# A four-layer graph network: nodes counted through two 56-wide one-hots, and twelve of sixteen tiles of the third layer looked up on TensorE

**Profile.** One profiled execution on the slowest core, in us unless ns is written; L12 is line 12 of the kernel. 1 busy time (PEld: TensorE's weight loads), 2 busy tenths in 40 slices (PEclk: granted clock), 3 DMA queues, 4 the chain that ended last, 5 costly groups with the idle time before them and its releaser, 6 DMA issues.

```text
span 3865.1 us, 51005 instructions
## 1 busy us (share of the span) xinstructions
PE 2873.6 (74%) x14338; PEld 2288.6 (59%) x14338; DVE 2726.1 (71%) x5687; ACT 982.6 (25%) x1768; POOL 2629.7 (68%) x2755
## 2 busy tenths in 40 slices
PE   6927888898888822888888886666627878788883
PEld 6915666666666612777777774433315667667662
DVE  7857777777777737988878775666524777777764
ACT  0002222222222201655655551000001111121110
POOL 0067777777777546777777774777743777777774
PEclk9997888788888856999989897888857989898896
DMA  3030111101111013111111112333301122212111
GB/s 103 0 97 8 8 21 8 21 8 21 8 8 21 6 24 97 20 20 20 20 20 18 20 15 43 79 78 75 76 18 28 29 44 30 43 32 44 42 30 23
DMA packets 153960, 128.25 MB, mean 33 GB/s; under 512 B 67713, under 2 KB 135947, under 8 KB 150722
## 3 DMA queue, kind: packets, MB, share of 16 engines
q1 hardware_dynamic: 72578, 99.91, 9.8%
q0 software_dynamic: 81344, 27.91, 7.9%
HBM read 97.62 MB, written 30.02 MB: 33 GB/s over the span
## 4 chain that ended last, share of the span: by engine, by line
POOL 49%; issue 23%; PE 9%; DMA 9%; DVE 8%; POOLq 1%; DVEq 1%; ACT 0%; ACTq 0%; SPq 0%
POOL gat L567 44%; DMA gat<-table,istage 6%; PE p_pair L1659 4%; POOL last_rows L619 2%; DMA gat<-table2f,istage 2%; POOL istage L558 2%; POOL starts L609 1%; PE p_pick L1937 1%; PE p_pair L1891 1%; DVE wide L1349 1%; DVE wide L1338 1%; DVE m L1548 1%; DVE stat_m L1301 1%; DVE stat_m L974 0%; DVE ab L1541 0%
## 5 line engine op out<-in xcount | busy, mean ns | idle before, releaser
L567 POOL DMA_INDIRECT gat<-table,istage x2050 | 2068.4, 1009 | 659.8 <-issue 566.1
L1633 PE MATMUL p_acc<-onehot,stat_m 128*112 128x448 bf16 x4000 | 1037.9, 427 | 178.7 <-DVEq L1398 133.6
L1633 PEld LDWEIGHTS p_acc<-onehot,stat_m 128*112 128x112 bf16 (+1 forms) x4000 | 948.2, 306 | 253.4 <-issue 173.5
L956 DVE TENSOR_SCALAR onehot<-iota_lo,lstage 128x448 bf16<-128x448 f16 x1200 | 416.0, 360 | 36.3 <-PE p_acc L1633 36.3
L567 POOL DMA_INDIRECT gat<-table2f,istage x350 | 346.6, 990 | 115.3 <-issue 94.0
L736 ACT ACTIVATE hid<-p_pair,b1c 128x512 f32<-128x512 f32 x200 | 137.6, 688 | 675.1 <-PE p_pair L1871 675.1
L1745 PE MATMUL p_pair<-stat_m,tabs 112*112 112x512 f16 x800 | 244.2, 467 | 45.3 <-DVE stat_m L1301 45.3
L1891 PE MATMUL p_pair<-w2t,hid 128*128 128x256 f32 x800 | 223.1, 429 | 1.8 <-DVEq L1547 1.8
L609 POOL DMA_INDIRECT starts<-rows,first_edge x56 | 58.6, 1046 | 239.0 <-DVEq L1272 207.4
L1312 DVE SCALAR_TENSOR_TENSOR prod<-onehot,row_high,p_pair 112x1024 f16<-112x1024 f16 x100 | 127.6, 1276 | 130.0 <-PE p_e L1759 74.9
L1937 PE MATMUL p_pick<-stat_m,tabs 112*112 112x384 f16 x400 | 108.8, 435 | 147.6 <-DVE stat_m L1301 147.6
(11 more groups left out here) (286 smaller groups left out, 4593.5 us busy)
## 6 DMA issues: line engine op xcount, KB each, us to landing
gat<-table,istage POOLq DMA_INDIRECT x2050, 2.4
onehot<-digits_t SPq DMA_DIRECT2D x50, 504.0 KB, 4.7
running<-wide SPq DMA_DIRECT2D x15, 1280.0 KB
stat_m<-starts SPq DMA_DIRECT2D x10, 1600.0 KB, 6.4
packed<-digits_t SPq DMA_DIRECT2D x50, 224.0 KB, 4.1
onehot<-digits_t SPq DMA_DIRECT2D x50, 168.0 KB, 4.1
starts<-wide SPq DMA_DIRECT2D x1, 8000.0 KB, 23.5
ea<-in_edge_attr_dram SPq DMA_DIRECT2D x50, 125.0 KB
```

Of the source, the lines that this page charges most:

```text
L567: pool.indirect_dma_start(row(s, t, d), None, table, bass.IndirectOffsetOnAxis(istage[:, s, d, t:t + 1], 0)).then_inc(s_gat[n][s], 16)
L956: row = v.tensor_scalar(onehot_row(4, g, 0, k), iota_lo[0:EP, :], lstage[:, s, 0, t:t + 1], None, ALU.is_equal)
L1633: last = te.matmul(acc, masks[:, s, q, :, g * og + k], onehot_row(ring, g, d, k), start=False, stop=False, skip_group_check=True)
```

**Old kernel.**

| what | value |
|---|---|
| time, median of 3 runs | 3861.49 us (3858.75 to 3866.43) |
| profiled execution, its own time | 3866.81 us |
| its span | 3865.1 us |
| PE busy | 2873.6 us (74%) |
| DVE busy | 2726.1 us (71%) |
| POOL busy | 2629.7 us (68%) |
| ACT busy | 982.6 us (25%) |
| mean granted TensorE clock | 0.84 |

**Reference program.**

```python
edge_index = jnp.stack([src, dst])
h = jnp.maximum(_layernorm(x, axis=-1), 0.0)
x = x + _L0_gnn_ref(h, edge_index, ...)       # degrees of both ends; sums at src and dst
h = jnp.maximum(_layernorm(x, axis=-1), 0.0)
x = x + _L1_gnn_ref(h, src, dst, edge_weight)
h = jnp.maximum(_layernorm(x, axis=-1), 0.0)
x = x + _L2_gnn_ref(h, edge_index, 0, ...)    # agg = segment_sum(h[row] * norm, col)
h = jnp.maximum(_layernorm(x, axis=-1), 0.0)
x = x + _L3_gnn_ref(h, edge_attr_16, ..., edge_index)
```

**Change tried.** The two digits of a node become 56 places and 56 groups (`Q`); a counting step takes 32 tiles instead of 16. The counts, 56 by 56, are copied to SBUF and regrouped by two matrix products into the layout of 112 by 28; the digits of the last edge are computed again for base 112. In the third layer twelve tiles of a chunk are looked up and four gathered, the third unit of 4 tiles uses a pair of PSUM banks (`p_ends`) instead of one bank, and the low and the high digits of a chunk are loaded by separate DMAs with semaphores of their own. GpSimd stages the indices of the next chunk at the third of the four gathers.

```diff
-DC = 16
+DC = 32
 DI = 4
-DU = 10
+DU = 2
+Q = 56
 BT = 160
 BLOCKS = TILES // BT
 BP = BT // (2 * CT)
-PT = {1: 4, 2: 9, 3: 3}
+STEPS = TILES // DC
+assert STEPS % DU == 1
+PT = {1: 4, 2: 12, 3: 3}
...
-        p_acc = ps("p_acc")
+        p_ends = ps("p_ends", (128, 2 * 512))
+        p_acc, p_pick = (p_ends[:, k * 512:(k + 1) * 512] for k in range(2))
         p_xt = ps("p_xt")
         p_pair = [ps(f"p_pair{k}", (128, 2 * 512)) for k in range(2)]
         p_a, p_b = (p_pair[0][:, k * 512:(k + 1) * 512] for k in range(2))
         p_c, p_d = (p_pair[1][:, k * 512:(k + 1) * 512] for k in range(2))
         p_e = ps("p_e")
-        p_pick = ps("p_pick")
...
-            a = dig_p[:, s * 2 * DC * NP:(s + 1) * 2 * DC * NP].rearrange("p (d o k t) -> p d o k t", d=2, k=NP, t=DI)
-            b = dig_g[:, s * 2 * DC * G:(s + 1) * 2 * DC * G].rearrange("p (d o k t) -> p d o k t", d=2, k=G, t=DI)
-            return a, b
+            at = slice(s * 2 * DC * Q, (s + 1) * 2 * DC * Q)
+            return [t[:, at].rearrange("p (d o k t) -> p d o k t", d=2, k=Q, t=DI) for t in (dig_p, dig_g)]
...
-                  2: [*(t[:, :].rearrange("p (q w) -> p q w", q=2) for t in p_pair),
-                      p_acc[:, :].rearrange("p (q w) -> p q w", q=2)]}
+                  2: [t[:, :].rearrange("p (q w) -> p q w", q=2) for t in (*p_pair, p_ends)]}
...
+                def load_low2(i, s, first=False):
+                    if not first:
+                        sp.wait_ge(s_oht[2], 2 * i + s - 1)
+                    at = bass.ds((i * (2 * CT) + (s * CT + CT - PT[2])) * EP, PT[2] * EP)
+                    sp.dma_start(lob[2][:, s, 0], digits_t[0].rearrange("t e -> (t e)")[at].unsqueeze(0)
+                                 .to_broadcast((NP, PT[2] * EP))).then_inc(s_lob[2][s], 16)
+                def load_high2(i, s, first=False):
+                    if not first:
+                        sp.wait_ge(s_masked[2], (2 * i + s) * UN[2] + (RING[2] - UN[2]))
+                    at = bass.ds((i * (2 * CT) + (s * CT + CT - PT[2])) * EP, PT[2] * EP)
+                    sp.dma_start(lob[2][:, s, 1], digits_t[1].rearrange("t e -> (t e)")[at].unsqueeze(0)
+                                 .to_broadcast((NP, PT[2] * EP))).then_inc(s_high2[s], 16)
+                def load_digits2(i, more=True):
+                    load_high2(i, 0)
+                    load_low2(i, 1)
+                    load_high2(i, 1)
+                    if more:
+                        load_low2(i + 1, 0)
...
-                load_digits(2, 0, first=True)
+                for s in range(2):
+                    load_low2(0, s, first=True)
+                for s in range(2):
+                    load_high2(0, s, first=True)
+                load_low2(1, 0)
                 with sp.Fori(1, BP + LAG + 1) as i:
-                    load_digits(2, i)
+                    load_digits2(i)
                 with sp.Fori(0, BLOCKS - 2) as o:
                     store_running(1, o)
                     with sp.Fori(0, BP) as k:
-                        load_digits(2, o * BP + k + (BP + LAG + 1))
+                        load_digits2(o * BP + k + (BP + LAG + 1))
                 store_running(1, BLOCKS - 2)
-                with sp.Fori((BLOCKS - 1) * BP + LAG + 1, PAIRS) as i:
-                    load_digits(2, i)
+                with sp.Fori((BLOCKS - 1) * BP + LAG + 1, PAIRS - 1) as i:
+                    load_digits2(i)
+                load_digits2(PAIRS - 1, more=False)
...
-                        if t == tiles - AHEAD and at_next is not None:
+                        if t == max(tiles - AHEAD, 2) and at_next is not None:
...
-            dve.wait_ge(s_const, 9)
+            dve.wait_ge(s_const, 11)
             c.link(v.tensor_copy(iota_lo[:, :], iota_lo_i))
             c.link(v.tensor_copy(n_f[:, :, :], ends[:, :, :]))
-            c.link(v.tensor_scalar(t_f[:, :, :], n_f[:, :, :], -(NP - 1) / 2.0, 1.0 / NP, ALU.add, ALU.mult))
+            c.link(v.tensor_scalar(t_f[:, :, :], n_f[:, :, :], -(Q - 1) / 2.0, 1.0 / Q, ALU.add, ALU.mult))
             c.link(v.tensor_scalar(t_f[:, :, :], t_f[:, :, :], MAGIC, None, ALU.add))
             c.link(v.tensor_scalar(t_f[:, :, :], t_f[:, :, :], -MAGIC, None, ALU.add))
             v.tensor_copy(group[:, :, :], t_f[:, :, :])
-            c.link(v.scalar_tensor_tensor(place[:, :, :], t_f[:, :, :], -float(NP), n_f[:, :, :], ALU.mult, ALU.add))
+            c.link(v.scalar_tensor_tensor(place[:, :, :], t_f[:, :, :], -float(Q), n_f[:, :, :], ALU.mult, ALU.add))
...
+            def digit_onehots(s, step, at):
+                dve.wait_ge(s_cnt_mm, step + 1)
+                for d in range(2):
+                    for out, digit in zip(digits(s), (place, group)):
+                        last = v.tensor_tensor(out[:, d], digit[:, d, at].rearrange("p (o t) -> p o t", t=DI)
+                                               .unsqueeze(2).to_broadcast((EP, DC // DI, Q, DI)),
+                                               iota_kt[:, :, :].unsqueeze(1)
+                                               .to_broadcast((EP, DC // DI, Q, DI)), ALU.is_equal)
+                last.then_inc(s_cnt_oh, 1)
             dve.sem_inc(s_cnt_mm, 2)
-            with dve.Fori(0, TILES // DC // DU) as i:
+            with dve.Fori(0, STEPS // DU) as i:
                 for s in range(DU):
-                    dve.wait_ge(s_cnt_mm, DU * i + s + 1)
-                    a, b = digits(s % 2)
-                    at = bass.ds(i * (DU * DC) + s * DC, DC)
-                    for d in range(2):
-                        for out, digit, k in ((a, place, NP), (b, group, G)):
-                            last = v.tensor_tensor(out[:, d], digit[:, d, at].rearrange("p (o t) -> p o t", t=DI)
-                                                   .unsqueeze(2).to_broadcast((EP, DC // DI, k, DI)),
-                                                   iota_kt[:, 0:k, :].unsqueeze(1)
-                                                   .to_broadcast((EP, DC // DI, k, DI)), ALU.is_equal)
-                    last.then_inc(s_cnt_oh, 1)
+                    digit_onehots(s, DU * i + s, bass.ds(i * (DU * DC) + s * DC, DC))
+            digit_onehots(0, STEPS - 1, slice((STEPS - 1) * DC, STEPS * DC))
...
+            dve.wait_ge(s_node, node_step["counted"])
+            v.tensor_copy(accs[0:Q, 0:2 * Q], p_a[0:Q, 0:2 * Q]).then_inc(s_counted, 1)
             dve.wait_ge(s_node, node_step["degrees"])
-            c.link(v.tensor_copy(degs[:, :, :], p_a[0:NP, 0:2 * G].rearrange("p (d g) -> p d g", d=2)))
+            c.link(v.tensor_copy(degs[:, :, :], p_d[0:NP, 0:2 * G].rearrange("p (d g) -> p d g", d=2)))
...
+                last_n = n_f[:, 1, TILES - 1:TILES]
+                group_l, place_l = dig_l[:, 1:2], dig_l[:, 0:1]
+                c.link(v.tensor_scalar(group_l, last_n, -(NP - 1) / 2.0, 1.0 / NP, ALU.add, ALU.mult))
+                c.link(v.tensor_scalar(group_l, group_l, MAGIC, None, ALU.add))
+                c.link(v.tensor_scalar(group_l, group_l, -MAGIC, None, ALU.add))
+                c.link(v.scalar_tensor_tensor(place_l, group_l, -float(NP), last_n, ALU.mult, ALU.add))
...
-                def chunk2(s, chunk, i_next, more=True):
+                def chunk2(i, s, chunk, i_next, more=True):
+                    dve.wait_ge(s_high2[s], (i + 1) * 16)
...
-                    chunk2(0, 2 * i, i)
-                    chunk2(1, 2 * i + 1, i + 1)
+                    chunk2(i, 0, 2 * i, i)
+                    chunk2(i, 1, 2 * i + 1, i + 1)
...
-            te.matmul(p_a[0:NP, 0:2 * G], zeros[0:1, 0:NP], zeros[0:1, 0:2 * G], start=True, stop=False,
+            te.matmul(p_a[0:Q, 0:2 * Q], zeros[0:1, 0:Q], zeros[0:1, 0:2 * Q], start=True, stop=False,
                       skip_group_check=True)
-            with pe.Fori(0, TILES // DC // DU) as i:
+            def count(s, step):
+                pe.wait_ge(s_cnt_oh, step + 1)
+                a, b = digits(s)
+                for d in range(2):
+                    for t in range(DC):
+                        last = te.matmul(p_a[0:Q, d * Q:(d + 1) * Q], a[:, d, t // DI, :, t % DI],
+                                         b[:, d, t // DI, :, t % DI], start=False, stop=False, skip_group_check=True)
+                last.then_inc(s_cnt_mm, 1)
+            with pe.Fori(0, STEPS // DU) as i:
                 for s in range(DU):
-                    pe.wait_ge(s_cnt_oh, DU * i + s + 1)
-                    a, b = digits(s % 2)
-                    for d in range(2):
-                        for t in range(DC):
-                            last = te.matmul(p_a[0:NP, d * G:(d + 1) * G], a[:, d, t // DI, :, t % DI],
-                                             b[:, d, t // DI, :, t % DI],
-                                             start=False, stop=False, skip_group_check=True)
-                    last.then_inc(s_cnt_mm, 1)
-            te.matmul(p_a[0:NP, 0:2 * G], zeros[0:1, 0:NP], zeros[0:1, 0:2 * G], start=False, stop=True,
```

(32 more changed lines are left out.)

**Effect.** New time over old: 0.9655, so faster.

The kernel takes 3728.33 us (median of 4 runs, 3725.79 to 3729.8) where the kernel before takes 3860.12 us on the same chip: a ratio of 0.9655, with a 95% interval of 0.9639 to 0.9672, or about 132 us less. The profiled execution has a span of 3724.0 us. The two profiled executions are 141 us apart: that of before took 3866.81 us, above its median, and that of after 3725.79 us, the fastest of its four.

The account below looks back on a forecast made before the run. Counting, bound by TensorE and VectorE, and the third layer, bound by GpSimd's gathers, were expected to pass savings on almost whole: 3861.5 - 37 - 60 = about 3765 us, range 3700 to 3830; faster 0.94, same 0.03, slower 0.03.

Parts of the forecast that it names:

- 37 us of counting: Counting: net saving forecast, 42 us from a stage of 125 us, less about 5 us given back.
- 60 us of the third layer: Third layer: saving forecast, from 470 us down to 410 us.
- GpSimd no longer holds the chunk: Third layer: four gathers a chunk instead of seven cost about 5.3 us, so GpSimd drops out as pace-setter.
- 8.2 us a chunk: Third layer: time per chunk, above VectorE's 7.3 us since pick, mask, fold and scan won't overlap fully.
- Three picks: Third layer: TensorE's three full lookup products a chunk take 7.3 us, or 8.3 us with about 1 us of folds.
- The clock: Third layer: granted clock of 0.80 expected to rise with shorter gaps; no new value given.
- the rival in which TensorE falls to half clock: Third layer: three picks take 11.7 us, the layer 180 us more, kernel near 4005 us; slower was given 0.03.
- splitting the digit loads: Third layer: separate loads remove most of VectorE's 53.1 us wait for digits.
- both bound the counting: Counting before the change: TensorE and VectorE each wait about 30 us for the other, so both set its time.
- the size of the product: Counting: 0.083 us per TensorE product instead of 0.104, if time follows loaded plus streamed columns; 133 us in all.
- the 125 us: Counting: time taken for the stage after the change, giving 42 us saved.
- the regrouping and the small operations: Counting: with longer first and last steps, two matrix products, a copy and four small operations give back about 5 us.

**Why the prediction was right, and where its steps were off.**

The prediction was 3765 us, from 37 us of counting and 60 us of the third layer; measured were 3728 us, inside the range, with 64 and 72 us in the trace. Faster was right, and both stages were rightly put on the path.

The main cause in the third layer, 72 us from table to table: GpSimd no longer holds the chunk. Before, seven gathers made a chunk 9.4 us long. With nine looked-up tiles kept and three gathers simply left out, the same stretch fell from 583 to 501 us; with twelve looked-up tiles and four gathers it is 511 us. The prediction had this step. Its 8.2 us a chunk, put together from VectorE's and TensorE's work, was a little too much: 394 us for 50 chunks are 7.9 us, of which the loop of pick and mask takes 7.00 us, the scans about 0.6 us, and the start and end of the layer the rest. Three picks took TensorE 6.0 us (198.3 + 102.6 us for 50 chunks) where the prediction had 7.3. The clock was rightly expected to rise, from 0.80 to 0.94; the rival in which TensorE falls to half clock didn't happen.

The prediction also said that splitting the digit loads removes most of VectorE's 53.1 us wait for them. That came true as a wait (6.7 us are left), but it was no saving of its own: with nine tiles and the split the layer took 583 us, as without it. What the split does is keep the gain. With twelve tiles and one load it took 629 us, longer than before the change, and the kernel 3847 us. A load then starts only after the last mask of the chunk that used its buffer, and has to land by the time the first mask of the next chunk is done; VectorE stood still for it 94 us, and the clock was 0.83 instead of 0.94, which made the picks longer too.

The main cause in counting, 64 us: TensorE's product of two one-hots (a load and a multiplication) fell from 0.104 to 0.057 us, which let VectorE's comparisons run without a gap, and these fell from 147 to 108 us of busy time, or 100 us from start to start. The prediction said that TensorE and VectorE, each waiting about 30 us for the other, both bound the counting. That was the first wrong step: TensorE's 27 us of waiting was one wait, at the start, while VectorE's 31 us were 48 waits, so TensorE alone set the pace. Steps of 32 tiles alone therefore changed nothing (1.0007, 0.9995 to 1.0018). The second wrong step was the size of the product, 0.083 us by the sum of the loaded and the streamed columns, or 133 us for all of them; and the 125 us that the sum then took for the stage lay below these 133 us without a reason, which only luck made harmless. The product took 0.057 us, and with the operands of the kernel before exchanged (28 loaded, 112 streamed) 0.102 us, with no gain in the kernel (0.9998, 0.9988 to 1.0008). The larger of the two operands fits all three; why it would set the time isn't shown. An estimate: in the kernel before, VectorE's four comparisons of a step start 1.0 and 0.3 us apart in turn, 2.6 us a step, so with a faster TensorE alone they would have held the stage at about 130 us of the 167; the further 30 us, down to 100, needed the shorter comparisons as well. The other terms were sound: the regrouping and the small operations cost 2.2 us (from VectorE's last comparison to the first row put it is 16.5 us instead of 14.3), the prediction had 5 with the longer steps.

The Trainium skill, in "TensorE: Matmul & The Clock Gate", section "LDWEIGHTS (loading the stationary operand)", gives a load as its columns divided by 1.2, in ns: by that, as an estimate, 93 ns for 112 columns and 47 ns for 56. The measured products, 104 and 57 ns, follow it with 10 to 11 ns on top; the exchanged one doesn't, for which the estimate is 23 ns of loading. By the formula in the section "Back-to-back issue gap" of the Trainium skill's same page, which is for a product by itself and by that section too low where loads and products alternate, 112 streamed columns take an estimated 49 ns at the fast clock; measured were 102 ns at a granted clock of 1.00.

**What to carry to other kernels.**

When two engines hand buffers to each other and both show idle time, count the waits: here the one that waited once, at the start, set the pace. A wait behind another bound was worth nothing to remove by itself (583 us with and without), but it became the bound when that one went (629 us), so the larger change needed both. For many small products between one-hots, two operands of equal width were the cheapest of the three shapes measured.

**What the hardware showed that was not expected.**

The counting products kept their time when the clock fell. In the windows of 20 us of the changed kernel (busy us of TensorE and of its loads first, granted clock third from the right) a step of 64 products takes 3.62 us throughout:

```profile
31.00:51.00 20.00, 14.49 (x256) 13.99 (x256) 20.00 (x20) 0.00 (x0) 0.00 (x0) 1.00 0.35 113
...
71.00:91.00 20.00, 18.10 (x320) 17.48 (x320) 20.00 (x21) 0.00 (x0) 0.00 (x0) 0.67 0.00 0
```

14.49 us for 256 products and 18.10 us for 320 are both 0.057 us each, at a granted clock of 1.00 and of 0.67 (a mean over stretches at 2.4 and at 1.2 GHz). The steps that start at 63.17 and 67.19 us, where the granted clock is 0.50, and those at 39.12 and 43.13 us, where it is 1.00, all take 3.62 us. So their pace was set by something that the granted clock didn't touch; what, isn't shown. The clock fell between 53 and 55 us, while TensorE worked 3.62 us and paused 0.4 us in turn; in the kernel before, whose counting ran without such pauses, it stayed at 1.00 from 31 to 198 us. And a narrow product isn't helped by loading its narrow side: 28 by 112 and 112 by 28 both took 0.10 us.
